# Graph attention with a residual norm: the weight goes into the queries, and the first pair is loaded and scheduled in another order

## The diff under test

The weight is turned by a transpose once, and TensorE multiplies it into the 256 queries of each pair instead of into the inputs. VectorE splits the queries of each pair. The keys are now the inputs as they are, and are split where they land, the low part over the plain one; of each chunk's three groups VectorE makes two low parts and GpSimd the third. The inputs no longer lie in the ring of `adj` slots, and the transfers of the first pair are ordered by half chunks. The first sum step follows 33 score groups instead of 38, with the lead growing to 38 by one group in each of chunks 2 to 6. In chunk 0 GpSimd, ScalarE and VectorE move 7, 6 and 3 blocks instead of 7, 4 and 5.

```diff
     LEAD = 38
+    FIRST_LEAD = 33
         if k == 0:
-            return 7, 4, 5
+            return 7, 6, 3
...
+        def lead(s):
+            return FIRST_LEAD + min(max(s // CHUNK_STEPS - 1, 0), LEAD - FIRST_LEAD)
...
         @block.sync
             sp.dma_start(weight_sb[:, :], weight_t).then_inc(weight_landed, 16)
-            for h in range(GROUPS):
-                hs = slice(h * GROUP, (h + 1) * GROUP)
-                sp.dma_start(inputs[:, hs], inputs_t[:, hs]).then_inc(first_inputs_landed[h], 16)
-                if h == 0:
-                    load_xt(0)
-            load_first_adj(0)
-            load_inputs(1)
-            load_first_adj(1)
-            load_inputs(2)
-            load_inputs(3)
-            load_first_adj(2)
-            load_first_adj(3)
+            load_xt(0)
+            for h, hs in enumerate((slice(0, GROUP), slice(GROUP, CHUNK))):
+                sp.dma_start(keys_sb[:, hs], inputs_t[:, hs]).then_inc(first_inputs_landed[h], 16)
+            for c in range(CHUNKS):
+                load_adj_half(c, 0)
+                if c + 1 < CHUNKS:
+                    load_inputs(c + 1)
+                load_adj_half(c, 1)
             load_xt(1)
...
         @block.tensor
-            def make_keys(h):
...
-                pe.matmul(sum_ps[h % 2][:, :, :].rearrange("p a n -> p (a n)"), weight_sb[:, :],
-                          inputs[:, h * GROUP : (h + 1) * GROUP],
-                          start=True, stop=True).then_inc(keys_made, 1)
+            def make_query(p):
+                pe.wait_ge(xt_landed[p % 2], 16 * (p // 2 + 1))
...
+                pe.matmul(sum_ps[(p + 1) % 2][:, 0, :], weight_rows[:, :], xt_sb[:, p % 2, :],
+                          start=True, stop=True).then_inc(queries_made, 1)
...
-            for h in range(3):
-                make_keys(h)
-            for r in range(LEAD):
+            pe.transpose(sum_ps[0][:, 1, :P], weight_sb[:, :], identity[:, :]).then_inc(weight_turned, 1)
+            pe.wait_ge(weight_ready, 1)
+            make_query(0)
+            for r in range(FIRST_LEAD):
                 scores(r)
-                if r % GROUPS == GROUPS - 1:
-                    for h in (2 * (r // GROUPS) + 3, 2 * (r // GROUPS) + 4):
-                        if h < KEYS:
-                            make_keys(h)
+                if r == 5 * GROUPS - 1:
+                    make_query(1)
             for s in range(ALL_STEPS):
-                if s + LEAD < ALL_GROUPS:
-                    scores(s + LEAD)
+                for r in range(s + lead(s - 1), s + lead(s) + 1):
+                    if r < ALL_GROUPS:
+                        scores(r)
                 sum_values(s)
+                if s % STEPS == 3 and s // STEPS + 2 < PAIRS:
+                    make_query(s // STEPS + 2)
...
         @block.scalar
             for g in range(ALL_UNITS):
                 exp(g)
-                if g + UNITS < ALL_UNITS:
+                if g == 1:
+                    mask(g + UNITS + 1)
+                if g >= 3 and g + UNITS < ALL_UNITS:
                     mask(g + UNITS)
...
         @block.vector
+            def split_query(p):
...
+                nc.vector.tensor_copy(query_hi[:, i, :], made).then_inc(query_hi_ready, 1)
+                dve.wait_ge(query_hi_ready, p + 1)
+                nc.vector.tensor_tensor(query_lo[:, i, :], made, query_hi[:, i, :].bitcast(F32),
+                                        ALU.subtract).then_inc(query_ready, 1)
...
+            for c in range(1, CHUNKS):
+                mask_scores(2 * c - 2)
+                keys_low(c * GROUPS)
+                keys_low(c * GROUPS + 1)
+                mask_scores(2 * c - 1)
+                if c == CHUNKS - 1:
+                    split_query(1)
+            mask_scores(UNITS - 2)
+            mask_scores(UNITS - 1)
             bias(0)
+            mask_scores(UNITS)
             for g in range(ALL_UNITS):
...
-                if g + UNITS < ALL_UNITS:
+                if g >= 1 and g + UNITS < ALL_UNITS:
                     mask_scores(g + UNITS)
...
+                if p >= -1 and u == 1 and p + 3 < PAIRS:
+                    split_query(p + 3)
...
         @block.gpsimd
-            def make_query(p):
...
+            def keys_low(h):
```

More of the change, by code:

```diff
@@ L85, in sb, with twice @@
             return ctx.enter_context(nc.sbuf_tensor(name, shape, dt))
+        def twice(name, shape):
+            at = nc.sbuf_base
+            plain = sb(name, shape, F32)
+            return plain, nc.alloc_sbuf_tensor_at(f"{name}_r", shape, F32R, offset=at)
         def psum(name, shape):
@@ L93, in gnn_attention_norm @@
         keys_hi = sb("keys_hi", [P, cols], F32R)
-        keys_lo = sb("keys_lo", [P, cols], F32R)
+        keys_sb, keys_lo = twice("keys", [P, cols])
         values_sb = sb("values_sb", [P, CHUNKS, BLOCKS, P], F32)
@@ L100, in gnn_attention_norm @@
         weight_sb = sb("weight_sb", [P, P], F32)
+        weight_rows = sb("weight_rows", [P, P], F32)
         identity = sb("identity", [P, P], F32)
@@ L121, in gnn_attention_norm @@
         sum_ps = [psum(f"sum_ps{i}", [P, 2, 2 * P]) for i in range(2)]
-        inputs = ring[:, SLOTS - 2 :, :, :].bitcast(F32).rearrange("p s a n -> p (s a n)")
         weight_landed = sem("weight_landed")
-        first_inputs_landed = [sem(f"first_inputs_landed{h}") for h in range(GROUPS)]
+        first_inputs_landed = [sem(f"first_inputs_landed{h}") for h in range(2)]
         inputs_landed = [sem(f"inputs_landed{c}") for c in range(CHUNKS)]
         values_landed = [sem(f"values_landed{i}") for i in range(CHUNKS)]
-        first_adj_landed = [sem(f"first_adj_landed{s}") for s in range(SLOTS)]
         adj_landed = [[sem(f"adj_landed{s}_{t}") for t in range(2)] for s in range(SLOTS)]
@@ L136, in gnn_attention_norm @@
         consts_ready = sem("consts_ready")
-        keys_made = sem("keys_made")
         keys_hi_ready = sem("keys_hi_ready")
         keys_ready = sem("keys_ready")
+        third_keys_ready = sem("third_keys_ready")
+        weight_turned = sem("weight_turned")
+        weight_ready = sem("weight_ready")
+        queries_made = sem("queries_made")
         query_hi_ready = sem("query_hi_ready")
@@ L186, in load_inputs @@
                 cs = slice(c * CHUNK, (c + 1) * CHUNK)
-                sp.dma_start(inputs[:, cs], inputs_t[:, cs]).then_inc(inputs_landed[c], 16)
+                sp.dma_start(keys_sb[:, cs], inputs_t[:, cs]).then_inc(inputs_landed[c], 16)
             def load_xt(p):
@@ L194, in load_x, with load_adj_half @@
                 sp.dma_start(x_sb[:, p % 2, :, :], rows_of(x, p)).then_inc(x_landed[p % 2], 16)
-            def load_first_adj(k):
-                sp.dma_start(ring[:, k, :, :], adj_chunk(k)).then_inc(first_adj_landed[k], 16)
+            def load_adj_half(k, t):
+                sp.dma_start(ring[:, k % SLOTS, t, :],
+                             adj_chunk(k)[:, t, :]).then_inc(adj_landed[k % SLOTS][t], 16)
             def load_adj(k):
@@ L207, in load_adj @@
                 for t in range(2):
-                    sp.dma_start(ring[:, k % SLOTS, t, :],
-                                 adj_chunk(k)[:, t, :]).then_inc(adj_landed[k % SLOTS][t], 16)
+                    load_adj_half(k, t)
             def move(k):
@@ L222, in _ @@
             sp.dma_start(weight_sb[:, :], weight_t).then_inc(weight_landed, 16)
-            for h in range(GROUPS):
-                hs = slice(h * GROUP, (h + 1) * GROUP)
-                sp.dma_start(inputs[:, hs], inputs_t[:, hs]).then_inc(first_inputs_landed[h], 16)
-                if h == 0:
-                    load_xt(0)
-            load_first_adj(0)
-            load_inputs(1)
-            load_first_adj(1)
-            load_inputs(2)
-            load_inputs(3)
-            load_first_adj(2)
-            load_first_adj(3)
-            load_xt(1)
[L236 to L240, removed]
+            load_xt(0)
[6 more added lines that the diff above has]
+                load_adj_half(c, 1)
+            load_xt(1)
+            for k in range(CHUNKS, SLOTS):
+                for t in range(2):
+                    load_adj_half(k, t)
             load_x(0)
             load_x(1)
-            sp.wait_ge(query_ready, 1)
+            sp.wait_ge(queries_made, 1)
             load_xt(2)
@@ L255, in _ @@
                 if c == CHUNKS - 1 and p + 3 < PAIRS:
-                    sp.wait_ge(query_ready, p + 2)
+                    sp.wait_ge(queries_made, p + 2)
                     load_xt(p + 3)
@@ L264, in _ @@
         def _(pe):
-            def make_keys(h):
[L266 to L271, removed]
-                pe.matmul(sum_ps[h % 2][:, :, :].rearrange("p a n -> p (a n)"), weight_sb[:, :],
-                          inputs[:, h * GROUP : (h + 1) * GROUP],
-                          start=True, stop=True).then_inc(keys_made, 1)
+            def make_query(p):
+                pe.wait_ge(xt_landed[p % 2], 16 * (p // 2 + 1))
+                if p == 2:
```

(108 more changed lines are left out.)

## The computation

```python
anchor_adj = jnp.einsum('md,de,ne->mn', x, weight, input)     # x, input: 6144 x 128; weight: 128 x 128
scores = jnp.where(adj > 0, anchor_adj, -2**32 + 1)           # adj: 6144 x 6144, int32
atten = softmax(scores / 0.07, axis=1)
out = layernorm(x + atten @ input, axis=-1)
```

## Where the time went without the edit

| what | value |
|---|---|
| time, median of 3 runs (lowest to highest) | 947.52 us (946.72 to 948.33) |
| the profiled execution: its time, its span | 947.93 us, 946.1 us |
| PE busy over the span | 920.8 us, 97% |
| PE busy and granted clock, 0 to 38.30 us | 30.98 us, 1.00 |
| PE busy and granted clock, 38.30 to 60.07 us | 12.31 us, 0.84 |
| granted clock of 50 to 60 us alone | 0.66 |
| PE busy and granted clock, 905.00 to 946.10 us | 32.59 us, 0.95 |
| DVE, ACT, POOL busy over the span | 749.1, 751.1, 683.4 us |

### One profiled run, no edit

One profiled execution on the slowest core, in us unless ns is written; L12 is line 12 of the kernel. 1 busy time (PEld: TensorE's weight loads), 2 busy tenths in 40 slices (PEclk: granted clock), 3 DMA queues, 4 the chain that ended last, 5 costly groups with the idle time before them and its releaser, 6 DMA issues.

```text
span 946.1 us, 12484 instructions
## 1 busy us (share of the span) xinstructions
PE 920.8 (97%) x4104; PEld 772.4 (82%) x4104; DVE 749.1 (79%) x914; ACT 751.1 (79%) x784; POOL 683.4 (72%) x875
## 2 busy tenths in 40 slices
PE   6879999999999999999999999999999999999987
PEld 3658888888888888888888888888888888888876
DVE  3897788878878878788788778887887788878885
ACT  4688797797977977978879779789797797797972
POOL 0477867876878778768777786787687867876774
PEclk9989999999999999999999999999999999999999
DMA  8978777877777768767786777686877776877732
GB/s 334 337 199 252 250 240 214 271 232 237 240 249 256 227 208 279 244 223 251 237 260 219 237 253 260 210 270 218 264 222 243 251 246 214 272 226 239 220 95 61
DMA packets 91905, 223.86 MB, mean 237 GB/s; under 512 B 13633, under 2 KB 65729, under 8 KB 91841
## 3 DMA queue, kind: packets, MB, share of 16 engines
q1 hardware_dynamic: 90816, 219.93, 72.4%
q0 software_dynamic: 1024, 3.15, 1.4%
HBM read 163.64 MB, written 3.15 MB: 176 GB/s over the span
## 4 chain that ended last, share of the span: by engine, by line
PE 94%; DVE 2%; DMA 2%; SPq 1%; issue 1%; ACT 0%; POOLq 0%; DVEq 0%; POOL 0%
PE sum_ps L312 51%; PE score_ps L292 14%; PE score_ps L290 14%; PE score_ps L291 14%; DMA ring<-inputs_t_dram 2%; DVE ring L404 1%; PE sum_ps L319 1%; PE sum_ps L272 1%; DVE ring L419 1%; SPq L216 0%; ACT ring L364 0%; DVE cols_of L426 0%; DMA cols_of<-ring 0%; SPq L225 0%; ACT cols_of L373 0%
## 5 line engine op out<-in xcount | busy, mean ns | idle before, releaser
L540 POOL COPY cols_of<-ring 32x768 f32<-32x768 f32 x755 | 624.2, 827 | 212.1 <-DVE ring L419 181.0
L312 PE MATMUL sum_ps<-cols_of,values_sb 128*128 128x256 f32 x2304 | 586.3, 379 | 2.6 <-DMA cols_of<-ring 2.6
L312 PEld LDWEIGHTS sum_ps<-cols_of,values_sb 128*128 128x128 f32 x2304 | 435.7, 189 | 82.8 <-issue 2.9
L364 ACT ACTIVATE ring<-ring,exp_bias 128x1536 f32<-128x1536 f32 x192 | 301.7, 1572 | 144.5 <-DVE exp_bias L414 142.2
L419 DVE STREAM_TRANSPOSE ring<-ring 128x1536 f32<-128x1536 f32 x192 | 339.6, 1769 | 83.2 <-ACT ring L364 83.1
L404 DVE CUSTOM_DVE_ANT_0 ring<-score_ps,ring 128x1536 f32<-128x1536 f32 x192 | 333.2, 1735 | 39.4 <-PE score_ps L292 36.4
L290 PE MATMUL score_ps<-keys_hi,query_hi 128*128 128x512 f32 x576 | 328.8, 571 | 9.5 <-DVE unit_max L404 9.5
L357 ACT ACTIVATE ring<-ring 128x1536 f32<-128x1536 int32 x192 | 282.5, 1472 | 11.9 <-DMA ring<-adj_dram 11.9
L292 PE MATMUL score_ps<-keys_hi,query_lo 128*128 128x512 f32 x576 | 227.9, 396 | 0.0
L291 PE MATMUL score_ps<-keys_lo,query_hi 128*128 128x512 f32 x576 | 226.2, 393 | 0.0
L373 ACT ACTIVATE cols_of<-ring 32x768 f32<-32x768 f32 x195 | 164.3, 842 | 8.1 <-DVE ring L419 4.8
(11 more groups left out here) (24 smaller groups left out, 135.4 us busy)
## 6 DMA issues: line engine op xcount, KB each, us to landing
ring<-adj_dram SPq DMA_DIRECT2D x178, 768.0 KB, 5.8
cols_of<-ring SPq DMA_DIRECT2D x572, 96.0 KB, 2.2
ring<-adj_dram SPq DMA_DIRECT2D x7, 1536.0 KB, 19.0
xt_sb<-x_t_dram SPq DMA_DIRECT2D x24, 128.0 KB, 5.8
values_sb<-values_dram POOLq DMA_DIRECT2D x16, 192.0 KB, 14.7
x_sb<-x_dram SPq DMA_DIRECT2D x24, 128.0 KB, 5.9
out_dram<-out_sb SPq DMA_DIRECT2D x24, 128.0 KB, 6.1
ring<-inputs_t_dram SPq DMA_DIRECT2D x3, 768.0 KB, 15.7
```

Of the source, the lines that this page charges most:

```text
L312: last = pe.matmul(sum_ps[p % 2][:, 0, :], values_sb[:, k % CHUNKS, b, :], probs, start=q == 0 and b == 0, stop=q == STEPS - 1 and b == BL ...
L364: nc.scalar.activation(unit(g), unit(g), ACT.Exp, bias=exp_bias[:, p % 3, t : t + 1], scale=SCALE, accum_out=unit_sum[:, p % 3, t, c : c + ...
L540: last = nc.gpsimd.tensor_copy(turned(k, a, c), quadrant(k, a, c))
```

## Forecast, written ahead of the run

TensorE never pauses from the first sum step to the drain, so time is that step's start plus the work still ahead. Gaining about 9.6 us and paying 12.9 gives 3 us more: 950.5 us, range 944.5 to 955.5.

## Timing with the edit

New time over old: 1.0073, so slower.

| | before | after |
|---|---|---|
| time, median (lowest to highest) | 947.86 us (946.72 to 948.33) | 954.92 us (953.25 to 955.21) |
| ratio, 95% interval | | 1.0073 (1.0055 to 1.0090): 7.1 us slower |
| the profiled execution: its time, its span | 947.93 us, 946.1 us | 954.66 us, 952.7 us |
| PE, POOL busy | 920.8 us, 683.4 us | 925.2 us, 660.7 us |

What follows compares the result with a forecast made beforehand.

Steps and rivals of the forecast that it cites:

- Work behind the first sum step grows by 12.9 us: From first sum step to drain: 22 query products of 0.43 us add 9.5 us, five score groups add 3.5 us.
- The second pair's rows hold TensorE in the opening: Opening, after unit 4: queries need rows landing at 30.1 us; units 5 to 7 start near 29, first exponential 37.5 to 40.
- The first step near 50.5 us: End of the opening: first sum step some 12.5 us after the first exponential, a gain of about 9.6 us on 60.07.
- The steps run at full speed from the first on: Behind the opening: every sum step was counted at 1.56 us, with no slower clock mentioned.
- The strongest other way: Opening at transfer pace: first exponential near 33 us, first step near 45.5, time about 945.5; faster by over 0.2% given 0.25.

## Looking back

### Why the prediction was right in direction and too small in size

The main cause of the 7.1 us is the 22 query products that now stand between sum steps. TensorE has no idle time there, before or after (853.82 of 853.82 us busy), so each costs its whole length: the pitch, the time from one pair's finished sum to the next, grew from 37.587 to 38.020 us, and the products alone, added to the kernel before, gave the same 38.020 us and 8.9 us in all. The twelve key products that the change takes away were no shorter in sum (12 x 0.86 against 24 x 0.43 us), but they lay in an opening that waits for transfers (TensorE stood 7.3 us for the inputs before, and 5.6 us for the second pair's rows after). The change removes work where TensorE had to wait anyway and adds nearly as much where it never waits.

The forecast was a sum: 12.9 us of work added behind the first sum step, less a start of that step that is 9.6 us earlier, 3.3 us in all. The added work was right. Of the 3.8 us between that sum and the 7.1 measured, 1.3 are the start of the first step and 2.3 the pace of the steps right behind it, and in both places TensorE ran at its lower clock, which the forecast had left out.

Point by point:

- **Work behind the first sum step grows by 12.9 us** (9.5 for the products, 3.5 for five score groups that no longer lie ahead of it). Right for the products: 22 x 0.434 = 9.55 us, and with them alone added the last copy but one came 9.48 us later. The groups' 5 x 0.69 = 3.45 us were not measured alone, but the sum for the kernel with 38 groups ahead again, in the table below, holds to 0.3 us.
- **The second pair's rows hold TensorE in the opening.** Right: their transfer is queued behind the inputs and `adj` and landed at 28.2 us, after TensorE had stood 5.6 us. The first exponential, which waits for all scores of the first pair, came at 39.4 us, inside the 37.5 to 40 that was forecast, in part by luck, as the next point shows.
- **The first step near 50.5 us.** It came at 51.8 us, 8.3 us earlier than before and not 9.6. That term of the sum was 1.3 us off. The three score units behind the wait for the rows had been put at 2.1 us each. But after 5.6 us of idle time TensorE's granted clock was 0.50, and the query product and the first of these units took 4.8 us, from 28.24 us until VectorE could mask that unit at 33.02. One stretch of the changed kernel (length, then busy time of PE, PEld, DVE, ACT and POOL, then the granted clock, the DMA share and GB/s) and one line of its timeline:

```profile
28.24:32.25 4.01, 4.01 (x9) 3.15 (x10) 0.00 (x0) 2.85 (x3) 2.54 (x4) 0.50 1.01 415
...
33.02 1.76 DVE L428 CUSTOM_DVE_ANT_0 ring<-score_ps,ring 128x1536 f32<-128x1536 f32 x1 [6.65 <-PE score_ps L299]
```

  At full clock the two take 0.43 + 2.1 = 2.5 us, so as an estimate from these rows the low clock delayed the first exponential by some 2.3 us; without it the exponential would have come near 37.1 us, below the range, so the other terms of the opening had been put some 1 us too long. With the rows loaded early that wait was gone, and the granted clock of that kernel was 1.00 from 25.0 to 33.4 us.
- **The steps run at full speed from the first on.** This was assumed without a word, and it is the larger miss. TensorE had idled 5.6 us ahead of the last score group before the first step, and from 49.43 to 56.26 us its granted clock was 0.50, the lower of its two levels:

```profile
49.43:56.26 6.83, 6.14 (x14) 4.40 (x15) 4.98 (x4) 6.79 (x8) 6.29 (x10) 0.50 0.48 117
56.26:62.00 5.74, 5.74 (x27) 4.92 (x26) 3.46 (x3) 5.68 (x7) 5.53 (x8) 0.99 0.84 220
```

  These are two stretches of the changed kernel (columns as above). The first two sum steps took 5.42 us in place of 3.1, so 2.3 us were lost. With all 38 score groups ahead of the first step again, that step came later, at 55.65 us, but at full clock, and the kernel took 952.3 us against 954.9. The kernel before fell to the low level too, after 6.1 us of idle time (granted clock 0.50 from 54.31 to 57.67 us), but its slow products lay ahead of its first step and were in that start already. One line of its timeline:

```profile
54.31 0.80 PE L290 MATMUL score_ps<-keys_hi,query_hi 128*128 128x512 f32 x1 [6.11 <-DVE unit_max L404]
```

- **The strongest other way: with the rows early, a first step near 45.5 us and a kernel near 945.5 us.** Loading the rows early alone brought the first step only to 50.35 us, because GpSimd then held it: it waited 10.7 us for a later `adj` transfer to issue values, and the kernel took 951.9 us. With the values issued behind GpSimd's moves as well, the step came at 46.2 us, and the kernel took 948.2 us, the same as before within the interval (ratio 0.9999 to 1.0017), since 1.5 us of low clock behind the first step and 13 us of added work remained. So early rows were not enough for that way, and its time left out the clock as well.

The sum from the first step on, with measured terms, comes within 1.1 us of the measured time for six kernels (in us, against the kernel before; the slow clock's share is the time of the first steps until the full clock is back, less 1.56 us a step):

| kernel | first step | slow clock behind it | work added behind it | sum | measured |
|---|---|---|---|---|---|
| as changed | -8.3 | +2.3 | +13.0 | +7.0 | +7.1 |
| rows of the second pair early | -9.7 | +1.5 | +13.0 | +4.8 | +4.4 |
| the same, values issued later | -13.8 | +1.5 | +13.0 | +0.7 | +0.7 |
| old lead of 38 groups | -4.4 | 0 | +9.5 | +5.1 | +4.8 |
| products of pairs 2 to 23 cut to 32 columns | -7.2 | +2.9 | +7.2 | +2.9 | +1.8 |
| kernel before plus 22 products | +0.3 | 0 | +9.5 | +9.8 | +8.9 |

First steps and clocks are those of the profiled executions; the one with the cut products took 950.3 us, 2.9 us more than the kernel before and 1.1 us more than its own median, the one with the values issued later 947.7 us, 0.5 us less than its median. What stays open is the rest between the last two columns, up to 1.1 us; the drain, where TensorE waits once more for about 2.5 us, took 0.9 us more or less from one profiled execution to the next.

### What to carry to other kernels

Where one engine is busy without a gap from some point on, the time is the moment at which that stretch starts plus the work that lies in it: count added work there at its full length, and removed work ahead of it only by how much earlier the stretch starts. Before an opening is credited with an earlier start, follow the program of every engine up to the first step, since one in-order wait for a transfer that is not needed yet (a later pair's rows, a later chunk of values) takes the place of the one that was removed. And ask at which clock the first work after an idle stretch runs.

### What the runs showed of the hardware that was not expected

A float32 product with 128 x 128 weights costs 0.43 us for 256 columns and still 0.17 us for 32, between other products with no gap. Cutting columns did not shorten its two weight loads (190 ns each, 0.41 us together in the trace).

A wait of the same length left TensorE's clock at either level. One line of the timeline of the kernel before, and one of the same kernel with 22 products added, whose opening is the same program:

```profile
45.85 0.50 PE L290 MATMUL score_ps<-keys_hi,query_hi 128*128 128x512 f32 x1 [3.36 <-DVE unit_max L404]
```

```profile
45.69 0.79 PE L290 MATMUL score_ps<-keys_hi,query_hi 128*128 128x512 f32 x1 [3.35 <-DVE unit_max L407]
```

Behind it the granted clock was 1.00 in the first (45.85 to 48.05 us) and 0.50 in the second (45.69 to 49.70 us).

Splitting the keys from SBUF made VectorE slow where GpSimd split at the same time, and did not slow GpSimd. Lines of both from the timeline of the changed kernel:

```profile
5.58 0.68 DVE L421 TENSOR_TENSOR keys_r<-keys,keys_hi 128x512 fp32r<-128x512 f32 x1
...
12.62 1.29 POOL L550 TENSOR_TENSOR keys_r<-keys,keys_hi 128x512 fp32r<-128x512 f32 x1 [3.46 <-ACT keys_hi L358]
...
12.71 2.34 DVE L421 TENSOR_TENSOR keys_r<-keys,keys_hi 128x512 fp32r<-128x512 f32 x2
...
18.30 1.29 POOL L550 TENSOR_TENSOR keys_r<-keys,keys_hi 128x512 fp32r<-128x512 f32 x1 [4.40 <-ACT keys_hi L358]
...
18.61 2.13 DVE L421 TENSOR_TENSOR keys_r<-keys,keys_hi 128x512 fp32r<-128x512 f32 x2
...
23.95 1.27 POOL L550 TENSOR_TENSOR keys_r<-keys,keys_hi 128x512 fp32r<-128x512 f32 x1 [4.35 <-ACT keys_hi L358]
...
24.33 2.04 DVE L421 TENSOR_TENSOR keys_r<-keys,keys_hi 128x512 fp32r<-128x512 f32 x2
```

Alone a low part takes VectorE 0.68 us; a pair that runs beside GpSimd's own takes 2.04 to 2.34 us, 0.7 to 1.0 us more than two alone. GpSimd's takes 1.27 to 1.29 us in all cases, also at 7.89 us, where VectorE was idle but for the first 0.1 us. The pair ends 1.14 to 1.15 us behind the end of GpSimd's instruction each time (15.05 against 13.91 us in the first case), as if VectorE had made no way until GpSimd was done. The Trainium skill (GPSIMD Engine Reference, 1. Specifications) says that GpSimd shares its SBUF interfaces with VectorE and that they contend when a VectorE instruction has two SBUF inputs. The trace agrees. In the kernel before a low part took 0.69 us, with one of the two inputs in PSUM, but GpSimd was idle beside most of them, so no run here shows whether the input from PSUM would have spared VectorE. The delay cost nothing here: TensorE waited 1.0 and 1.2 us for low parts, but then 5.6 us for the second pair's rows.
